# A transformer block on one core: shared products placed among routing and attention, last stage by diagonal matrices

### What is the reference?

```python
mod = (silu(c) @ wmod).reshape(8, 6, 1, 256)
sa, ca, ga, sb, cb, gb = (mod[:, i] for i in range(6))      # ga, gb: magnitude at least 0.25
h = layernorm(x) * (1 + ca) + sa                            # x: 8 x 256 x 256, float32
x = x + ga * attention(h)                                   # 16 heads of 16
h = layernorm(x) * (1 + cb) + sb
xf = h.reshape(2048, 256)
logits = xf @ cls_w.T * silu(xf @ gate_w.T)                 # 14 experts
scores = softmax(abs(logits))
idx = top_k(scores + extra_bias, 2)
w = take(1 + scores * extra_scale, idx)
o = (silu(xf @ wg.T) * (xf @ wu.T)) @ wd.T                  # per expert, 176 wide; only the 2 chosen count
y = sum over the 2 chosen of w * o
z = (silu(xf @ sg.T) * (xf @ su.T)) @ sd.T                  # shared part, 352 wide
return x + gb * (y + z)
```

### What does the change do?

The shared part's gate/up products start directly behind the last attention product, one side at a time between the last batch's steps, and further pairs stand ahead of and around the routing's products; the product back uses other banks. The order of the last batches' steps on ScalarE, VectorE and GpSimd follows. The table's product comes two gate/up pairs earlier, the row numbers are computed before the weights, and the last three multiplications of the shared part go from GpSimd to VectorE. The first two blocks' rows are turned ahead of down(2).

Rows of h in DRAM become twice as wide: the gate stands beside them, is gathered with them, and VectorE multiplies each block's result by it where it was a copy. GpSimd issues block n's scatter before the gather for block n + 8. In the block loop ScalarE makes, for each tile and choice, a diagonal matrix of the weights. At the end TensorE multiplies the loaded rows by these matrices and sums the two choices in PSUM; VectorE adds two tiles at a time to x. The loads come in five pieces of 2, 2, 4, 4 and 4 tiles, and ScalarE's queue stores the result.

```diff
 GATHERS = 8
+PICKS = ((0, 2), (2, 4), (4, 8), (8, 12), (12, 16))
 EPS = 1e-5
...
     mod_scr = nc.dram_tensor("mod_scr", (BATCH, 4 * HID), F32, kind="Internal").ap()
-    h2_rows = nc.dram_tensor("h2_rows", (T, HID), F32, kind="Internal").ap()
+    h2_rows = nc.dram_tensor("h2_rows", (T, 2 * HID), F32, kind="Internal").ap()
...
-        with nc.sbuf_tensor("gathered", [P, GATHERS, HID], F32) as gathered:
+        with nc.sbuf_tensor("gathered", [P, GATHERS, 2 * HID], F32) as gathered:
             pass
...
+        diag = h2[:].rearrange("p t (c i) -> p t c i", c=2)
         picked = wgu[:].rearrange("p k e n -> p (k e n)")[:, 0:TILES * 2 * HID].rearrange("p (c t d) -> p c t d", t=TILES, c=2)
...
-        GATE_UP, DOWN, COUNTS, TABLE = (bank[0:2], bank[4:6]), bank[6:8], bank[2], bank[3]
+        GATE_UP, DOWN, COUNTS, TABLE = (bank[0:2], (PV, B)), (A, C), bank[2], bank[3]
...
                 sp.wait_ge(h2_done, b + 1)
-                sp.dma_start(h2_rows[b * SEQ:(b + 1) * SEQ, :].rearrange("(t p) d -> p t d", p=P),
-                             h2[:, b * TPB:(b + 1) * TPB, :]).then_inc(h2_out, 16)
+                rows = h2_rows[b * SEQ:(b + 1) * SEQ, :].rearrange("(t p) d -> p t d", p=P)
+                sp.dma_start(rows[:, :, 0:HID], h2[:, b * TPB:(b + 1) * TPB, :]).then_inc(h2_out, 16)
+                sp.dma_start(rows[:, :, HID:2 * HID], gates[:, b:b + 1, :].to_broadcast((P, TPB, HID))).then_inc(h2_out, 16)
...
                 sp.wait_ge(ob_out[r], 16 * ((BLOCKS - r + 3) // 4))
-            n = TILES // 4
-            for q in range(4):
+            for q, (first, last) in enumerate(PICKS):
                 for choice in range(2):
-                    at = 1 + choice * T + q * n * P
-                    sp.dma_start(picked[:, choice, q * n:(q + 1) * n, :],
-                                 chosen[at:at + n * P, :].rearrange("(t p) d -> p t d", p=P)).then_inc(picked_in[q], 16)
-            for t in range(0, TILES, 2):
-                sp.wait_ge(result_done, t + 2)
-                sp.dma_start(out_d[t * P:(t + 2) * P, :].rearrange("(t p) d -> p t d", p=P), x[:, t:t + 2, :]
-                             ).then_inc(stored_out, 16)
-            sp.wait_ge(stored_out, 8 * TILES)
+                    at = 1 + choice * T
+                    sp.dma_start(picked[:, choice, first:last, :],
+                                 chosen[at + first * P:at + last * P, :].rearrange("(t p) d -> p t d", p=P)).then_inc(picked_in[q], 16)
...
                     pass
-                elif j < 2:
-                    pe.wait_ge((exp_done, pv_evac)[j], BATCH * (HEADS, 2)[j])
-                    pe.wait_ge(on_done, 2 * (BATCH - 1 + j))
+                elif j == 0:
+                    pe.wait_ge(exp_done, BATCH * HEADS)
+                elif j == 1:
+                    pe.wait_ge(pv_evac, 2 * BATCH)
+                    pe.wait_ge(v_done, BATCH)
                 else:
...
                 if c == 0:
+                    pe.wait_ge(on_done, 2 * BATCH)
                     pe.wait_ge(wo_evac, BATCH)
...
             pe.wait_ge(sgu_in, 16)
+            gate_up(0, sides=(0,))
             turn_output(LAST)
-            gate_up(0, sides=(0,))
+            turn_second(ROUTED)
+            gate_up(0, sides=(1,))
             turn_back(LAST)
+            router(ROUTED)
+            gate_up(1, sides=(0,))
             project_out(LAST)
-            gate_up(0, sides=(1,))
-            turn_second(ROUTED)
-            router(ROUTED)
-            gate_up(1)
+            gate_up(1, sides=(1,))
+            gate_up(2)
+            gate_up(3)
             turn_second(LAST)
             router(LAST)
-            for j in range(2, 6):
-                gate_up(j)
+            gate_up(4)
+            gate_up(5)
             down(0)
             gate_up(6)
...
             down(1)
-            for j in range(9, 12):
-                gate_up(j)
+            gate_up(9)
...
             mm.then_inc(ps_table, 1)
-            down(2)
-            pe.wait_ge(z_evac, HEAD + 2 * (CHUNKS - 1))
-            pe.wait_ge(ffn_w_in, 64)
-            pe.wait_ge(pads_done, 2)
-            pe.wait_ge(slots_known, 1)
+            gate_up(10)
+            gate_up(11)
...
+            pe.wait_ge(gu_evac, HEAD + 2 * 11)
             turn_rows(0)
             turn_rows(1)
+            down(2)
+            pe.wait_ge(ffn_w_in, 64)
+            pe.wait_ge(pads_done, 2)
+            pe.wait_ge(slots_known, 1)
+            pe.wait_ge(rows_known, 2)
             expand(0, 0, expert(0))
+            pe.wait_ge(z_evac, HEAD + 2 * (CHUNKS - 1))
...
             down(3)
+            pe.wait_ge(diag_done, 2 * TILES)
+            def weigh_rows(t):
+                at = t % 2 * HID
+                for choice in range(2):
+                    mm = pe.matmul(bank[t // 2 % 4][:, at:at + HID], diag[:, t, choice, :], picked[:, choice, t, :],
+                                   start=(choice == 0), stop=(choice == 1))
+                mm.then_inc(psSum, 1)
+            for q, (first, last) in enumerate(PICKS):
+                pe.wait_ge(picked_in[q], 32)
+                for t in range(first, last):
+                    after(pe, result_done, t - 7)
+                    weigh_rows(t)
...
             keep_turned_output(LAST)
-            keep_gate_up(0)
-            keep_gate_up(1)
+            for j in range(4):
+                keep_gate_up(j)
...
             act.activation(r3[0][:], lg[:, :, EXPERTS:], ACT.Silu).then_inc(route_silu, 1)
-            keep_gate_up(2)
             act.wait_ge(route_step, 4)
             act.activation(r3[2][:], r3[1][:], ACT.Exp).then_inc(route_exp, 1)
-            for j in range(3, 6):
+            for j in range(4, 6):
                 keep_gate_up(j)
...
                 keep_gate_up(j)
-            keep_down(2)
...
             keep_rows(1, 1)
+            keep_down(2)
+            act.wait_ge(wsel_known, 1)
...
                     keep_rows(n + 2, u)
+                if n < 2 * TILES:
+                    t, choice = n // 2, n % 2
+                    act.activation(diag[:, t, choice, :], ident[:], ACT.Copy, scale=wsel[:, choice, t:t + 1]).then_inc(diag_done, 1)
...
-            for t in range(TILES):
-                act.wait_ge(picked_in[t // 4], 32)
-                act.activation(picked[:, 0, t, :], picked[:, 0, t, :], ACT.Copy, scale=wsel[:, 0, t:t + 1]).then_inc(weighted, 1)
+            for t in range(0, TILES, 2):
+                act.wait_ge(result_done, t + 2)
+                act.dma_start(out_d[t * P:(t + 2) * P, :].rearrange("(t p) d -> p t d", p=P), x[:, t:t + 2, :]
+                              ).then_inc(stored_out, 16)
+            act.wait_ge(stored_out, 8 * TILES)
...
                 weighed_by_sum(LAST, qt)
+            keep_turned(ROUTED)
+            keep_logits(ROUTED)
             keep_attention(LAST)
...
             statistics2(LAST)
-            keep_turned(ROUTED)
-            keep_logits(ROUTED)
             normalise2(LAST)
...
+            dve.wait_ge(ps_table, 1)
+            step(dve.tensor_scalar(tokf[:], TABLE[:, 0:BLOCKS], -1.0, 0.0, ALU.add, ALU.max))
+            step(dve.tensor_copy(tok[:], tokf[:]))
+            dve.tensor_scalar(tok[:], tok[:], T - 1, None, ALU.bitwise_and).then_inc(rows_known, 1)
+            step(dve.scalar_tensor_tensor(out=destf[:], in0=TABLE[:, 0:BLOCKS], scalar=0.0, in1=padn[:], op0=ALU.is_equal, op1=ALU.mult))
+            step(dve.tensor_tensor(destf[:], destf[:], TABLE[:, 0:BLOCKS], ALU.add))
+            dve.tensor_copy(dest[:], destf[:]).then_inc(rows_known, 1)
             for choice, onehot in enumerate((first_of, second_of)):
...
                 step(dve.tensor_reduce(wsel[:, choice, :], tie, AX.X, ALU.add))
-            dve.wait_ge(ps_table, 1)
-            step(dve.tensor_scalar(tokf[:], TABLE[:, 0:BLOCKS], -1.0, 0.0, ALU.add, ALU.max))
-            step(dve.tensor_copy(tok[:], tokf[:]))
-            step(dve.scalar_tensor_tensor(out=destf[:], in0=TABLE[:, 0:BLOCKS], scalar=0.0, in1=padn[:], op0=ALU.is_equal, op1=ALU.mult))
-            step(dve.tensor_tensor(destf[:], destf[:], TABLE[:, 0:BLOCKS], ALU.add))
-            dve.tensor_copy(dest[:], destf[:]).then_inc(rows_known, 1)
-            dve.tensor_scalar(tok[:], tok[:], T - 1, None, ALU.bitwise_and).then_inc(rows_known, 1)
+            dve.sem_inc(wsel_known, 1)
+            for j in range(9, 12):
+                gate_times_up(dve, j)
             dve.wait_ge(ps_gu, 3 * CHUNKS)
...
                     dve.wait_ge(ob_out[r], n * 4 - 4 * r)
-                dve.tensor_copy(ob[r][:], OUT[u][:, 0:HID]).then_inc(ob_done, 1)
+                dve.tensor_tensor(ob[r][:], OUT[u][:, 0:HID], hb[n % GATHERS][:, HID:2 * HID], ALU.mult).then_inc(ob_done, 1)
             blocks(dve, body)
-            def add(t):
-                dve.wait_ge(gated, t + 1)
-                dve.tensor_tensor(x[:, t, :], x[:, t, :], picked[:, 1, t, :], ALU.add).then_inc(result_done, 1)
...
                 add_shared(b)
-            for t in range(TILES):
```

(36 more changed lines are left out.)

### What does the profiler show before the change?

One profiled execution on the slowest core, in us unless ns is written; L12 is line 12 of the kernel. 1 busy time (PEld: TensorE's weight loads), 2 busy tenths in 40 slices (PEclk: granted clock), 3 DMA queues, 4 the chain that ended last, 5 costly groups with the idle time before them and its releaser, 6 DMA issues.

```text
span 459.3 us, 7233 instructions
## 1 busy us (share of the span) xinstructions
PE 397.9 (87%) x2357; PEld 273.3 (60%) x2357; DVE 270.2 (59%) x587; ACT 169.6 (37%) x357; POOL 200.2 (44%) x217
## 2 busy tenths in 40 slices
PE   7969797999999999899887999989999999999300
PEld 7836443666666656566454476576777777776300
DVE  6566647487786868735436639614555655444593
ACT  2210434557575666545322522312222222321330
POOL 4120004207292525441005372257777777774272
PEclk9785789799999999999879999989999999999855
DMA  7496703354342704118008407213333333341772
GB/s 252 100 174 189 135 3 92 89 117 117 71 138 51 180 24 101 49 13 282 1 0 302 185 23 151 48 55 95 103 103 97 102 103 105 97 111 59 254 234 72
DMA packets 37816, 51.41 MB, mean 112 GB/s; under 512 B 4942, under 2 KB 32846, under 8 KB 37526
## 3 DMA queue, kind: packets, MB, share of 16 engines
q1 hardware_dynamic: 32502, 38.37, 32.1%
q0 software_dynamic: 4320, 11.80, 8.5%
q10 hardware_dynamic: 960, 0.79, 0.6%
HBM read 27.97 MB, written 10.13 MB: 83 GB/s over the span
## 4 chain that ended last, share of the span: by engine, by line
PE 74%; DVE 15%; issue 3%; DMA 3%; SPq 2%; ACT 1%; POOL 0%; DVEq 0%; POOLq 0%; ACTq 0%
PE bank L781 11%; PE bank L705 9%; PE bank L796 9%; PE bank L500 8%; PE bank L463 7%; PE bank L536 5%; DVE mx L1052 5%; PE bank L719 4%; PE bank L564 4%; PE bank L488 3%; DVE wgu L1351 3%; PE bank L789 2%; PE bank L522 2%; PE bank L771 2%; PE bank L587 2%
## 5 line engine op out<-in xcount | busy, mean ns | idle before, releaser
L1052 DVE TENSOR_REDUCE mx<-bank 128x2 f32<-128x512 f32 x128 | 85.0, 684 | 47.4 <-PE bank L500 46.2
L864 ACT ACTIVATE probs<-bank 128x512 f32<-128x512 f32 x128 | 72.1, 597 | 56.0 <-PE bank L522 55.8
L500 PE MATMUL bank<-kst,qst 48*128 48x256 f32 x256 | 58.9, 342 | 15.9 <-DVE mx L1052 12.4
L500 PEld LDWEIGHTS bank<-kst,qst 48*128 48x128 f32 x256 | 38.2, 201 | 44.4 <-DVE mx L1052 22.7
L781 PE MATMUL bank<-wgu,hbT 128*128 x180 | 60.9, 461 | 0.6 <-ACT hbT L950 0.6
L1475 POOL DMA_INDIRECT chosen<-ob,dest x45 | 44.9, 998 | 19.5 <-issue 10.7
L522 PE MATMUL bank<-qst,kst 50*128 50x256 f32 x256 | 51.8, 321 | 0.9 <-ACT probs L864 0.9
L1465 POOL DMA_INDIRECT gathered<-h_rows,tok x45 | 44.6, 992 | 16.6 <-issue 14.8
L1307 DVE TENSOR_TENSOR hg<-bsil,bank 128x176 f32<-128x176 f32 x45 | 15.2, 338 | 55.4 <-ACT bsil L959 46.4
L796 PE MATMUL bank<-wd,hgT 96*128 x180 | 46.4, 379 | 0.6 <-DVE hgT L1327 0.6
L796 PEld LDWEIGHTS bank<-wd,hgT 96*128 96x128 f32 x180 | 33.9, 189 | 12.7 <-issue 3.8
(11 more groups left out here) (184 smaller groups left out, 669.2 us busy)
## 6 DMA issues: line engine op xcount, KB each, us to landing
wgu<-in_wgu SPq DMA_DIRECT2D x2, 2464.0 KB
wgu<-chosen SPq DMA_DIRECT2D x8, 512.0 KB, 7.6
qst<-qk_hi SPq DMA_DIRECT2D x28, 128.0 KB, 3.1
kst<-qk_hi SPq DMA_DIRECT2D x28, 128.0 KB, 4.0
mod<-mod_scr SPq DMA_DIRECT2D x8, 384.0 KB, 3.9
wd<-in_wd SPq DMA_DIRECT2D x2, 1232.0 KB
h_rows<-h SPq DMA_DIRECT2D x8, 256.0 KB, 5.6
out<-x SPq DMA_DIRECT2D x8, 256.0 KB, 2.2
```

Source lines behind the costliest of these rows:

```text
L500: mm = pe.matmul(SM[e][:, qt * SEQ:(qt + 1) * SEQ], qst[b % STACKS][rows, pair, qt * P:qt * P + P], kst[b % STACKS][rows, pair, :], start= ...
L864: act.activation(probs[:, (g % 2) * 4 + j], ST[h % 2][:], ACT.Exp).then_inc(exp_done, 1)
L1052: dve.tensor_reduce(mx[b % 2][:, :, at], SM[e][:].rearrange("p (t k) -> p t k", t=TPB), AX.X, ALU.max).then_inc(max_done, 1)
```

### How long did it take before?

| what | value |
|---|---|
| median of 3 runs | 461.47 us (459.38 to 463.6) |
| the profiled execution's own time | 461.21 us |
| its span in the profile | 459.3 us |
| TensorE (PE) busy | 397.9 us, 87% of the span |
| VectorE (DVE) busy | 270.2 us, 59% |
| ScalarE (ACT) busy | 169.6 us, 37% |
| GpSimd (POOL) busy | 200.2 us, 44% |
| mean granted clock of TensorE | 0.916 |
| moved by DMA | 51.41 MB, mean 112 GB/s |
| chain that ended last | PE 74%, DVE 15%, issue 3%, DMA 3% |

### What did the forecast say?

TensorE was taken to set the pace to the end of the 45 blocks, then VectorE and the loads of the chosen rows. Sum: 461.5 - 4.5 - 6 = 451 us, range 446 to 457.5.

### What happened to the run time?

Change in run time: -3.1%.

The changed kernel took 448.18 us (median of 4 runs, 445.09 to 449.58) against 461.86 us before (4 runs, 459.38 to 463.6). The ratio is 0.9692, with a 95% interval from 0.9655 to 0.9729: some 14 us less.

A forecast was written before the change was run, and what follows sets the result against it.

The forecast's parts named there:

- Between attention and blocks: From attention to the first block: filled holes and a kept-up clock save 4 to 5 us; no product is removed.
- the term set against it: Between attention and blocks: a new wait, down(2) needing the last gate/up pair evacuated and multiplied, perhaps 2 us.
- the terms written out: Between attention and blocks: about 2 and 1.7 us lost to the clock, 1.25 us TensorE standing, against perhaps 2 us new wait.
- 4 to 5 us: Between attention and blocks: the saving counted from filled holes and the clock, after the new wait; 4.5 us in the sum.
- the clock behind the table: Between attention and blocks, 300 to 305 us: granted clock of 0.66, about 1.7 us lost.
- In the blocks: In the 45 blocks: TensorE is full, so wider gather and gate product cost nothing if GpSimd keeps up.
- The feared rival: In the 45 blocks: double-width gather costs GpSimd 0.3 us more each, losing 13 us, 464 us; chance of slower 0.07.
- The last chain: Behind the blocks: the end moves from 451.93 us to about 445.5 us, 6 us saved, if the clock holds.
- that landing: In the last stage: last load lands at 441.31 us, followed by four tiles, 3.4 us, and the last sum, 0.7 us.
- If the clock holds: In the last stage: condition for the 6 us saved; expected to hold, with pauses between pieces near 1 us.
- the prediction's case of half the clock throughout: In the last stage: at half clock 16 tiles take 27 us from the first landing, losing the end's gain.

### Why was the prediction right in its sum, and where its terms were off?

The prediction said 451 us; 448.18 us were measured. Its terms were 4.5 us between the attention and the blocks, nothing in the blocks, and 6 us in the chain of the last stage. In the profiles these came to 8.0, 0.1 and 2.2 us, and 4.4 us more came behind the last store, for which it had no term. The main cause of the measured gain is two parts of nearly the same size. The new order of the shared products behind the attention, alone, took the kernel from 462.38 to 453.51 us. The last stage on TensorE, alone, took it to 453.1 us. About half of the second part (4.4 of 8.6 us in its trace) is not in the work of that stage: GpSimd no longer works at the end, and the end no longer waits for it.

- **Between attention and blocks: right in mechanism, too small.** The prediction said that the change removes no product there, but fills holes and keeps the clock up. That held: with the new order alone the way from the last attention product to the first block's turned product fell from 82.8 to 74.6 us, and of the four holes of 0.69 to 1.79 us behind the attention one of 0.78 us was left. With the whole change TensorE's idle time on this way fell from 5.9 to 1.4 us and its busy time, for the same products, from 76.9 to 73.4 us: 4.5 us by holes, 3.5 us by the clock. The step that failed is the term set against it: the third product back, down(2), was said to need the last gate/up pair evacuated and multiplied, at some 2 us. It needs only the multiplications of its own chunk (`sg_mul` up to 9), the last of which ended at 279.8 us. In the trace down(2) started at 296.73 us, directly behind the turned rows. The other miss is in the sum: the terms written out come to 3 us without the holes of 0.76, 0.69, 1.79 and 0.78 us and to 7 us with them, so that "4 to 5 us" took in only a part of their 4.0 us. Clock and holes as read from the rows, 2 + 1.7 + 1.25 + 4.0 us, come to 9 us against the 8 us found. The 1.7 us of them that lay in the clock behind the table can't be booked to the order with certainty: with the table moved back the clock stayed up there, and in one execution of the new order it fell there. That one took 78.2 us on this way; the other four profiles of the new order took 74.6 to 74.9 us.
- **In the blocks: right.** They took 111.9 us before and 111.8 us after. The feared rival, 0.3 us more of GpSimd for a gather of double width, didn't come: a gather took 992 ns before and 988 ns after in the mean. Its rows landed later (3.5 us behind the issue in the median, 2.9 us before), of which the time of the blocks shows nothing; eight gathers are issued ahead.
- **The last chain: too large.** The prediction took the last landing from the profile before, 17.8 us behind the last block's result (441.3 against 423.5 us), with four tiles (3.4 us) and one sum (0.7 us) behind it: 22 us. The changed kernel's profile has 26.5 us, against 28.8 us before. The step that failed is that landing, carried over to another order of loads. With the last stage alone, where the clock stayed at 1.00, the last tiles landed 20.0 us behind the last block's result, 2.2 us later than the term, and the last sum ended 4.6 us behind them: 24.6 us in all. That landing was not the release either, by a little: TensorE was released by the landing of tiles 4 to 7, 13.0 us behind the last block's result, and needed 10.78 us for the twelve tiles ahead of it. In the changed kernel's profile the landings were much the same (13.4 and 20.4 us), but the clock was at half for part of the time, the twelve tiles took 12.33 us, and TensorE was the later one by some 2 us. "If the clock holds" was the right condition: that it didn't hold cost about 1.6 us here, not the 6 us that the prediction's case of half the clock throughout would have taken. Over the six profiles with this last stage the chain took 24.3 to 26.5 us. Why the loads landed later wasn't tried; they come in smaller pieces and partly beside the stores.
- **Behind the last store: not seen.** Before, the end came 4.8 us after the last store had landed; after, 0.4 us. GpSimd multiplied by the gates until 451.65 us, and its closing drain ended at 459.1 us, 7.4 us later; the last store had landed at 454.5 us. The profile before shows this as a wait of 4.6 us of the sync engine at the end of the program, put down to another engine than GpSimd. The change takes GpSimd's part out of the last stage, so its drain ended at 424.8 us and nobody waited. This was shown by adding one small GpSimd operation to the changed kernel: behind the first of the last sums the kernel took 446.68 us, behind the last of them 451.33 us on the same chip. In all eight traces the pause was 4.8 to 5.7 us where GpSimd worked up to the last sums, and 0.4 us where it didn't.

The middle gave 3.5 us more than was said and the last chain 3.8 us less: that these cancelled is luck. The unseen 4.4 us stood on top, and the range was wide enough to hold them. The two parts alone gained 8.9 and 9.3 us by their medians, the whole some 14 us, so they don't add up in full. The intervals of the ratios are about 2 us to either side; in the profiles the last chain shows 2 us of the shortfall, 24.6 us with that part alone against 26.5 us with the whole, most of it by the clock. Whether the rest is chance wasn't settled.

### What carries over to other kernels?

Look at what each engine does last, and at the closing instructions of every sequencer, not only at the chain that ends with the last sum: taking the last share of work off GpSimd removed a pause of 4.4 us here that the chain to the last sum doesn't contain. When independent products are to fill waits, check in the source which semaphore value each consumer really needs, and add up all the holes that the timeline names. In a last stage fed by several loads, don't carry a landing over from the old order of loads, and ask which landing releases a run of work without holes: where compute per piece is about as long as the load, as here (3.4 to 3.6 us for four tiles, 3.3 to 3.8 us between their landings), it can be an early one.

### What did the runs show of the hardware?

- GpSimd's closing drain is long and of nearly one length: 7.4 to 7.5 us passed from the end of its last operation to the drain's end, behind a product of 128x256 elements (drain of 8313 ns), behind a scatter (8627 ns), and a drain of 7575 ns stood behind a small memset for which GpSimd had waited. The Trainium skill, page "VectorE: DVE Perf Modes", section "The DRAIN you can't avoid", says of the drains in the preamble and postamble that they take a constant 12 ns or so on all five engines. The closing drains here stand at a line of the kernel's own program, so that they may be others than those it means. Of that length are only the sync engine's before (13 ns) and ScalarE's after (8 ns); GpSimd's, TensorE's (4083 ns before) and VectorE's (622 ns before) are not. For these drains the measurement decides.
- The granted clock fell to its lower level at places that differ from execution to execution of one program. In one execution of the new order it read 0.50 behind the table's products, and two gate/up pairs took 9.57 instead of 6.96 us; in others it stayed at 1.00. The last twelve tiles took 10.73 us in one execution at full clock and 12.33 us in one in which it fell. Differences of 2 to 3 us between single profiles say nothing of a change before the clock of the stretch has been read.
- An indirect gather of rows of 2 KB took GpSimd no more time than one of 1 KB: 988 against 992 ns in the mean of 45.
